# Linear-attention stage: five transposes of a sequence written as plain fp32 products with the identity

### What does this kernel compute?

```python
def _phi(x):
    return jax.nn.elu(x) + 1.0
q = _phi(jnp.einsum('btd,dh->bth', x, W_q))     # h: 64
k = _phi(jnp.einsum('btd,dh->bth', x, W_k))
v = jnp.einsum('btd,dh->bth', x, W_v)
def step(carry, inp):
    S, z = carry
    q_t, k_t, v_t = inp
    S = S + k_t[:, :, None] * v_t[:, None, :]
    z = z + k_t
    o_t = jnp.einsum('bij,bj->bi', S, q_t)
    denom = jnp.maximum(jnp.sum(z * q_t, axis=-1, keepdims=True), 1e-06)
    return ((S, z), o_t / denom)
(_, _), oT = lax.scan(step, (S0, z0), (qT, kT, vT))
return jnp.einsum('bth,hd->btd', jnp.swapaxes(oT, 0, 1), W_o)
...
x = _layernorm(x + _L3_attn_ref(x, ...), axis=-1)
gate_logits = tokens.astype(jnp.float32) @ gate_w.T    # 16 experts, top 1
```

### Which lines change?

The transposes of the linear stage are issued as ordinary matrix products with the identity as the moving operand, in fp32, where they were TensorE's transpose mode. Operands, PSUM targets, order and semaphores stay. The other stages that call the same helper keep transpose mode.

```diff
--- before.py
+++ after.py
@@ -302,10 +302,13 @@
             wait_apart(sp, xt_ps, done + q.back(3), passed)
             sp.dma_start(xs[q.slot][:, :, :], xg[:, bass.ds(2 * q.n, 2), :]).then_inc(x_loaded[q.slot], 16)
 
-        def transpose_x(pe, q, done):
+        def transpose_x(pe, q, done, plain=False):
             pe.wait_ge(x_loaded[q.slot], 16 * (done // SLOTS + q.turn + 1))
-            pe.transpose(p0[:, 0:P], xs[q.slot][:, 0, :], ident[:, :])
-            pe.transpose(p0[:, P:S], xs[q.slot][:, 1, :], ident[:, :]).then_inc(xt_ps, 1)
+            for t in range(2):
+                out_t, in_t = p0[:, t * P:t * P + P], xs[q.slot][:, t, :]
+                last = (pe.matmul(out_t, in_t, ident[:, :], start=True, stop=True) if plain
+                        else pe.transpose(out_t, in_t, ident[:, :]))
+            last.then_inc(xt_ps, 1)
 
         def copy_xt(act, q, done):
             act.wait_ge(xt_ps, done + q.n + 1)
@@ -1004,7 +1007,7 @@
                 at = behind(far, 1)
                 if (q := far(0)):
                     wait(pe, xt_sb, g + q.n)
-                    transpose_x(pe, q, g)
+                    transpose_x(pe, q, g, plain=True)
                 if (q := at(2)):
                     s = q.slot % 2
                     pe.wait_ge(am_sb, 2 * (q.n + 1))
@@ -1038,15 +1041,17 @@
                     pe.wait_ge(o3_sb, q.n + 1)
                     wait(pe, ot3_sb, q.n)
                     wait(pe, res_sb, n + q.n)
-                    pe.transpose(po1[:, 0:P], o3[q.slot % 2][:, :, :].rearrange("p t d -> p (t d)"),
-                                 ident[:, :]).then_inc(ot3_ps, 1)
+                    pe.matmul(po1[:, 0:P], o3[q.slot % 2][:, :, :].rearrange("p t d -> p (t d)"), ident[:, :],
+                              start=True, stop=True).then_inc(ot3_ps, 1)
                 if (q := far(5)):
                     pe.wait_ge(ln_x, 2 * (n + q.n + 1))
                     if at(2):
                         pe.wait_ge(o3_sb, at(2).n + 1)
                     wait(pe, xrt_sb, a + q.n)
-                    pe.transpose(po0[:, S:S + P], rows3[q.slot][:, 0, 0:D], ident[:, :])
-                    pe.transpose(po0[:, S + P:2 * S], rows3[q.slot][:, 1, 0:D], ident[:, :]).then_inc(xrt_ps, 1)
+                    for t in range(2):
+                        last = pe.matmul(po0[:, S + t * P:S + t * P + P], rows3[q.slot][:, t, 0:D], ident[:, :],
+                                         start=True, stop=True)
+                    last.then_inc(xrt_ps, 1)
                 if (q := at(0)):
                     xq = xt[q.slot][:, 1:1 + S]
                     pe.wait_ge(xt_sb, g + q.n + 1)
```

### What does the profiler show before the change?

The page is one execution under the profiler, slowest core; times in us unless marked ns, Lnnn a source line. Parts: engine busy times, 40 slices in busy tenths (PEclk is TensorE's granted clock), DMA queues, the critical chain, the costliest instruction groups (busy, mean ns, idle before and its releaser), DMA issues.

```text
span 1386.9 us, 33085 instructions
## 1 busy us (share of the span) xinstructions
PE 1094.8 (79%) x9623; PEld 737.4 (53%) x9623; DVE 840.9 (61%) x3277; ACT 643.4 (46%) x1505; POOL 374.5 (27%) x602
## 2 busy tenths in 40 slices
PE   3998999886399994877779989998877889729940
PEld 1334444433288883766645555555566678616720
DVE  2788999994333334985545666667445577742237
ACT  2487777764244441554325655665633433204410
POOL 4001333334345444332200000000012133333553
PEclk9999999997599997999967999999999755559975
DMA  4322333311566677310032221221000011034523
GB/s 140 82 69 77 89 89 89 82 34 45 166 191 203 202 204 241 90 42 28 32 80 60 61 63 48 62 61 38 18 33 33 24 41 42 32 110 119 161 66 91
DMA packets 146573, 119.22 MB, mean 86 GB/s; under 512 B 16657, under 2 KB 134674, under 8 KB 146322
## 3 DMA queue, kind: packets, MB, share of 16 engines
q1 hardware_dynamic: 137488, 101.27, 25.8%
q0 software_dynamic: 7168, 14.37, 3.0%
q10 hardware_dynamic: 1794, 2.02, 0.5%
HBM read 47.26 MB, written 23.41 MB: 51 GB/s over the span
## 4 chain that ended last, share of the span: by engine, by line
PE 52%; DVE 20%; issue 11%; POOL 6%; DMA 4%; ACT 4%; SPq 2%; ACTq 1%; DVEq 1%; POOLq 0%
PE po L1531 7%; PE po L475 5%; PE pm L438 5%; PE pt L1525 4%; PE pm L1525 4%; DVE xg L341 3%; POOL rstd L332 3%; PE pm L425 3%; PE p L394 3%; DVE mx L656 3%; DVE st L320 2%; PE p L515 1%; PE p L537 1%; DVE mv L323 1%; PE p L572 1%
## 5 line engine op out<-in xcount | busy, mean ns | idle before, releaser
L656 DVE TENSOR_REDUCE mx<-pm 128x2 f32<-128x512 f32 (+1 forms) x512 | 304.2, 617 | 117.5 <-PE pm L451 73.6
L600 ACT ACTIVATE ex<-pt 128x512 f32<-128x512 f32 (+1 forms) x512 | 268.9, 547 | 163.3 <-PE pt L444 86.1
L329 POOL TENSOR_SCALAR ve<-mv 128x2 f32<-128x2 f32 x96 | 22.2, 232 | 645.7 <-DVE mv L323 645.6
L438 PE MATMUL pm<-ks,qs 64*128 64x256 bf16 (+1 forms) x1024 | 172.5, 259 | 7.6 <-DVE mx L656 5.3
L444 PE MATMUL pt<-qs,ks 64*128 64x256 bf16 (+1 forms) x1024 | 164.4, 250 | 0.7 <-ACT ex L600 0.3
L1605 POOL DMA_INDIRECT result<-ye,to_row x128 | 122.4, 957 | 153.8 <-issue 108.7
L475 PE MATMUL po<-ex,va 128*32 128x256 f32 (+1 forms) x2048 | 153.1, 370 | 0.0
L438 PEld LDWEIGHTS pm<-ks,qs 64*128 64x128 bf16 x1024 | 73.9, 98 | 88.6 <-issue 51.4
L1531 PE MATMUL po<-he,we 128*128 128x256 f32 (+1 forms) x448 | 112.9, 395 | 0.6 <-DVE yt L1569 0.4
L425 PE MATMUL pm<-hide_q,half_id 64*128 64x256 bf16 (+1 forms) x512 | 88.6, 259 | 14.8 <-DVE mx L656 9.5
L1531 PEld LDWEIGHTS po<-he,we 128*128 128x128 f32 x448 | 85.0, 190 | 19.3 <-DVE yt L1569 0.6
(11 more groups left out here) (294 smaller groups left out, 2478.8 us busy)
## 6 DMA issues: line engine op xcount, KB each, us to landing
we<-in_pack SPq DMA_DIRECT2D x40, 514.5 KB, 3.7
xs<-xg SPq DMA_DIRECT2D x96, 128.0 KB, 2.0
qs<-parts SPq DMA_DIRECT2D x192, 64.0 KB, 2.0
ks<-parts SPq DMA_DIRECT2D x192, 64.0 KB, 2.0
we<-in_pack SPq DMA_DIRECT2D x16, 512.0 KB, 3.7
xe<-sorted SPq DMA_DIRECT2D x56, 132.0 KB, 2.3
yr<-result SPq DMA_DIRECT2D x48, 128.0 KB, 2.2
xr<-xg SPq DMA_DIRECT2D x32, 128.0 KB, 2.3
```

Source lines behind the costliest of these rows:

```text
L438: last_m = pe.matmul(mine[:, e * S + k0:e * S + k1], queries, keys[:, k0:k1], start=not causal, stop=e == 1 or not causal)
L600: nc.scalar.activation(ex[j % 2][:, :, :].rearrange("p (e g) k -> p g e k", g=2)[:, 1 - u, :, lo:S], pt[:, u, :].rearrange("p (b k) -> p b ...
L656: nc.vector.tensor_reduce(mx[q.slot % 2][:, qt, u, 2 * b:2 * b + 2], pm[:, u, :].rearrange("p (b k) -> p b k", k=S)[:, :, 0:hi], AX.X, ALU ...
```

### How fast was the old version?

| what | us |
|---|---|
| measured time, median of 3 | 1388.37 (1384.55 to 1390.38) |
| profiled execution, its own time | 1388.65 |
| its span | 1386.9 |
| TensorE (PE) busy | 1094.8 |
| TensorE weight loads (PEld) busy | 737.4 |
| VectorE (DVE) busy | 840.9 |
| ScalarE (ACT) busy | 643.4 |
| GpSimd (POOL) busy | 374.5 |

### What did the forecast say?

TensorE was taken to bound the linear stage wherever its clock is low. Fast cycles' gain less slow cycles' added work, 13 x (0.67 x 1.7 - 0.33 x 1.1) = 10 us saved, gave 1378 us, range 1363 to 1401.

### What happened to the run time?

Change in run time: +0.57%.

The kernel takes 1397.54 us with the change (median of 11 runs, 1392.57 to 1400.78) against 1389.83 us before on the same chip: a ratio of 1.0057, 95% interval 1.0043 to 1.0072. The change makes it slower by a little over half a per cent, where a faster kernel (1378 us) was forecast. The profiled execution took 1395.83 us, its span is 1394.1 us, 7.2 us more than before.

What follows compares the result with a forecast made beforehand.

Steps and rivals of the forecast that it cites:

- the change adds work to the engine that bounds the stage: Linear stage, TensorE: five plain products per sequence add 1.1 us per cycle at low clock, about half at high clock.
- longer real products raise the clock and hold it: Linear stage, TensorE: longer real products were expected to raise the clock more often and hold it longer.
- dense, long products would raise the clock so often that two thirds of the full cycles are fast: Linear stage: two thirds of some 13 full cycles fast, each 1.7 us shorter; 10 us saved after the added work.
- The rival that was named: Linear stage: clock stays low, TensorE bounds 13 to 16 cycles, each paying 1.1 us; about 1404 us; chance of slower 0.25.
- The size of a fast cycle: Linear stage, full clock: L1030 to L1107 falls from 4.06 to 2.03 us plus 0.33; cycle about 6.9 us, from 8.61.

### Why was the prediction wrong?

The main cause of the slowdown: in the second half of the linear stage (1120 to 1200 us) the change lengthens a cycle, the time from one sequence to the next, that TensorE bounds at 1.2 GHz, and the clock never rises to pay for it. From 1120 to 1200 us TensorE is busy 80.00 of 80 us at a granted clock of 0.51, and the eight cycles between the eighth and the sixteenth sequence take 80.90 us in place of 70.73: 10.17 us lost. The first seven cycles give 4.09 us back, of which 1.05 us go to a later start of the first.

**That the change adds work to the engine that bounds the stage held; its size was a little too small.** It was put at 1.1 us per cycle at the low clock and is 1.28: cycles at the low clock grew from 8.98 to 10.26 us. The first product of each group costs more than the 0.43 us that one costs in a row of equal ones: from the product for the attention's result to the next one 0.57 us pass, where with a transpose it was 0.25.

**That longer real products raise the clock and hold it held at most for the first half (1080 to 1120 us).** Between 1080 and 1120 us the granted clock went from 0.70 to 0.87, and the first seven cycles from 50.65 to 46.56 us. The reason given, that these are real products, did not hold: with each transpose issued twice and no plain product the clock there was 0.86 and the time 46.51 us. Nor is more work enough: with plain products for the result and the rows alone the first seven cycles took 51.46 us. What the trace shows is where the clock stood at the start: before the change it was 0.50 from 1078 to 1090 us, with TensorE busy 11.12 of 12 us, and with the change it was full by 1084. The Trainium skill (TensorE: Matmul & The Clock Gate, Part 4: PE-mode transpose) says that transposes do not count as busy for the clock in the way products do. The trace does not agree for this stage: two fp32 transposes in the place of each product gave 0.86 where the products gave 0.87.

**The step that failed is that dense, long products would raise the clock so often that two thirds of the full cycles are fast.** In the second half none was: once the clock had fallen at about 1121 us, it rose next at about 1203 us, eight cycles later (0.50 from 1122 to 1202 us), though each cycle has the same long products as before and TensorE has no gap. The rival that was named, a clock that stays low and a time of about 1404 us, is what happened in this half; the kernel came out below it because only these eight cycles paid, not 13 to 16, and because of the gain of the first half.

**That the clock stayed low there goes with the cycle's length and not with the instructions' kind; why is open.** With each transpose issued twice a cycle at the low clock took 10.05 us, the clock rose in some (0.63 over these 80 us), and the kernel took 1390.73 us. With one transpose more, 0.21 us, so eleven and no plain product, the cycle was 10.26 us as with the change, TensorE had 80.00 busy us of 80 at 0.50, and the kernel took 1396.08 us: 5.35 us for 1.7 us of work. So two kernels with different instructions and equal cycles of 10.26 us both lose the rises, and one with cycles a little shorter does not. On the longer side the evidence is weak: with the change and a transpose more, cycles at the low clock took 10.36 us and the clock rose again (0.65), but in the fastest of six executions (1393.67 us), and the median, 1395.8 us, is hardly below the change's. With the change and a sixth plain product five of ten runs took 1397.22 to 1400.79 us and only three 1384.49 to 1389.09. That equal cycles meet the clock's changes always in the same place is a possible reading; that rises only grow rarer as TensorE's work per cycle grows is another, and these runs do not decide between them.

**The size of a fast cycle was wrong too.** It was put at 6.9 us, by halving TensorE's part of one loop. With one plain product per sequence more than the change has, in the fastest of ten runs, whose clock was 0.87 over this stretch, seven of eight cycles took 8.29 to 8.91 us and the whole kernel 1384.49 us (median of the ten 1398.0). There another loop sets the pace: from the normalisation of a router row over GpSimd and a scatter, with a transfer of 2.45 us, to the next normalisation 8.24 us pass without TensorE; four times in these eight cycles VectorE waited for that scatter. Before the change a cycle took 8.84 us in the mean (70.73 / 8), so by that loop a clock that is always high would have saved about 0.6 us of it (8.84 - 8.24) and not 1.7; that is an estimate, some 5 us over eight cycles, against 10 lost when it stays low.

With the two transposes of the input alone made plain products the kernel took 1385.07 us, 0.9983 (0.9964 to 1.0002) of the time before, with a cycle of 8.65 us and a clock of 0.73 in the second half; with the other three alone it took 1393.14 us, 1.0034 (1.0014 to 1.0053). So what such a change does to the time hangs on where its cycles leave the clock, which the rows of before did not show.

The Trainium skill (Perfetto Trace Analysis, Transposes) advises to use transpose mode for a logical transpose and not a standard product. The trace agrees: at the low clock and in equal surroundings two transposes took 0.46 us, two plain products 0.99.

### What carries over to other kernels?

Price added work on a half-clock engine at its half-clock cost, and count a clock that may rise as a chance, not as a term: with each transpose issued twice, one execution had cycles from 8.0 to 10.4 us, as the clock rose or did not. Before hoping for a faster loop, look for the next loop behind it; the one over GpSimd and its scatter left about 0.6 us per cycle to be won, by the estimate above. One transpose of 0.21 us per cycle moved the time by 5.35 us, with the clock, so compare several cycle lengths before a cause is named.

### What was not expected of the hardware?

TensorE stood at 1.2 GHz for 80 us in which the trace shows it busy without a gap (80.00 of 80 us at 0.51, and at 0.50 with eleven transposes in place of the five products), so being busy did not by itself bring the full clock. With each fp32 transpose issued twice the clock between 1080 and 1120 us was as high as with plain products (0.86 and 0.87, before 0.70). And one and the same kernel, the change with a sixth product, took 1384.49 us in a run at a mean clock of 0.911 and 1399.47 us in one at 0.886.
